# Merging the token stages and the attention of one half of the tokens with those of the other in each engine's program

## The edit

Token stages 1 to 5 and attentions 1 to 4 are cut by halves of the tokens. Each engine's program for them is made by two generators, one for attention and one for token stages, which yield a planned time ahead of each piece of work; `together` always takes the piece with the earlier time. The order is so fixed when the program is built, and the engines still work through it in order. Attention (s, half 0) is planned beside token stage (s, half 1), and attention (s, half 1) beside token stage (s + 1, half 0). The top-k attention stays one run of 8 units. Stages 0, 5 (self), 6 and 7 are as before.

```diff
+TILE_US = 1.75
+PHASE_US = {"proj": 3.6, "residual": 2.5, "norm": 2.5, "spread": 2.5, "down": 14.0, "q": 4.5, "qkv": 11.5}
+UP_US = {"gelu": 19.0, "gelu_tanh": 15.0, "swiglu": 31.0}
+UNIT_US = {"cross": 7.0, "window": 5.5, "topk": 19.0}
+def together(*lanes):
+    due = []
+    for lane in lanes:
+        at = next(lane, None)
+        if at is not None:
+            due.append([at, lane])
+    while due:
+        first = min(range(len(due)), key=lambda n: (due[n][0], n))
+        at = next(due[first][1], None)
+        if at is None:
+            due.pop(first)
+        else:
+            due[first][0] = at
...
-            act_attention(act, 0)
-            for s in range(1, STAGES):
-                act_token(act, s)
-                if s + 1 < STAGES:
-                    act_attention(act, s)
+            act_self(act, 0)
+            together(attentions(act_self_end, act_short, act_topk, act), tokens(act_token, act))
+            act_self(act, 5)
```

```diff
+            banks = (2, 3) if s in MIDDLE else (2, 3, 0, 1)
...
+                    for m in range(FT):
+                        yield tile_at(it, m)
+                        n = it["lin"] + m
+                        act.wait_ge(lin_full, n + 1)
+                        func = {"gelu_tanh": ACT.Gelu_apprx_tanh, "gelu": ACT.Gelu, "swiglu": ACT.Silu}[how]
+                        nc.scalar.activation(h[:, m, 0:W], ps[:, bank(n), 0:W], func, bias=bias_col(bname, m)).then_inc(bank_free(n), 1)
...
+                cols = W if kind == "cross" and e == E - 1 else CW
+                nc.scalar.activation(probs_cross[n % NR][:, 0:cols], ps[:, PS_EXP + n % 2, 0:cols], ACT.Exp, scale=SCALE).then_inc(exp_done, 1)
```

More of the change, by code:

```diff
@@ new lines, with phase_us, phases_of @@
+UP_US = {"gelu": 19.0, "gelu_tanh": 15.0, "swiglu": 31.0}
+UNIT_US = {"cross": 7.0, "window": 5.5, "topk": 19.0}
+BEGIN_US, END_US, LOAD_US = 6.0, 4.0, 3.0
+def phase_us(ph):
+    return UP_US[ph[3]] if ph[0] == "up" else PHASE_US[ph[0]]
+def phases_of(st):
+    phases = [("proj", *st["proj"]), ("residual", st["ln"])] if st["proj"] else [("norm", st["ln"])]
+    phases.append(("spread", st["ln"]))
+    if st["mlp"]:
+        up_w, up_b, kind, dn_w, dn_b, gate = st["mlp"]
+        phases += [("up", up_w, up_b, kind), ("down", dn_w, dn_b, gate), ("residual", st["ln2"])]
+        if st["ln2"]:
+            phases.append(("spread", st["ln2"]))
+    if st["out"]:
+        phases.append(st["out"])
+    return phases
@@ L184, in __init__ @@
         self.stages = []
-        self.xt_last_product = []
-        self.h_last_product = []
+        self.xt_done = []
+        self.uses = []
+        used = [0] * 8
         for s, st in enumerate(TOKEN_STAGES):
             chunks = CHUNKS[s]
[L189 to L192, removed]
-            else:
[L194 to L202, removed]
-            items = []
[L204 to L266, removed]
@@ new lines, in __init__, with take, number_spread @@
+            latest = {}
+            banks = (2, 3) if s in MIDDLE else (2, 3, 0, 1)
+            def take(count):
+                for _ in range(count):
+                    bank = banks[len(self.uses) % len(banks)]
+                    self.uses.append((bank, used[bank]))
+                    used[bank] += 1
+                n["lin"] += count
+                return n["lin"] - count
+            def number_spread(it):
+                it["lin"] = take(KT)
+                it["xt"] = n["xt"]
+                n["xt"] += 1
+                latest[it["c"]]["spread"] = it
@@ new lines, in __init__ @@
+            for m, it in enumerate(items):
+                kind, c = it["kind"], it["c"]
+                mine = latest.setdefault(c, {})
+                it["early"] = kind == "spread" and m > 0 and items[m - 1]["kind"] == "qkv"
+                if kind in ("proj", "down"):
+                    it["lin"] = take(2)
+                    which = "added0" if kind == "proj" else "added1"
+                    n[which] += it["nt"]
+                    it["added"] = n[which]
+                    it["norm"] = (n["ln"], it["norm"][0]) if it["norm"] else None
+                    if kind == "down":
+                        it["up"] = mine["up"]
+                if kind in ("residual", "norm"):
+                    if it["spec"][1]:
+                        it["ln"] = n["ln"]
+                        n["ln"] += 1
+                        mine["ln"] = it["ln"]
+                    else:
+                        it["store"] = n["store"]
+                        n["store"] += 1
+                if kind == "spread":
+                    it["ln"] = mine["ln"]
+                    if not it["early"]:
+                        number_spread(it)
+                if kind == "up":
+                    it["spread"] = mine["spread"]
+                    it["normed"] = mine["ln"] + 1
+                    it["lin"] = take(FT * (2 if it["spec"][3] == "swiglu" else 1))
+                    self.xt_done.append(n["lin"])
+                    it["h"] = n["h"]
+                    n["h"] += 1
+                    mine["up"] = it
+                if kind in ("q", "qkv"):
+                    it["spread"] = mine["spread"]
+                    qw = it["w"] if wide(ATTENTION[s]) or s > 5 else min(it["w"], max(0, OWN - it["t0"] * P))
+                    it["tiles"] = [("q", k, qw) for k in range(KT) if qw]
+                    if kind == "qkv":
+                        it["tiles"] += [("k", k, it["w"]) for k in range(KT)]
+                    it["lin"] = take(len(it["tiles"]))
+                    it["split"] = n["split"]
+                    n["split"] += len(it["tiles"])
+                    if kind == "qkv":
+                        following = items[m + 1] if m + 1 < len(items) else None
+                        if following and following["kind"] == "spread" and s == 0:
+                            latest[following["c"]]["ln_of_spread"] = True
+                            number_spread(following)
+                        it["values"] = take(it["nt"] // 2)
+                    self.xt_done.append(n["lin"])
@@ L508, in bias_col_head_last, with bank, bank_free, wait_emptied @@
             return bias_cols_hl[:, c:c + 1]
[L510 to L516, removed]
+        def bank(n):
+            return order.uses[n][0]
+        def bank_free(n):
+            return lin_free[bank(n)]
+        def wait_emptied(eng, n):
+            eng.wait_ge(bank_free(n), order.uses[n][1] + 1)
+        def lin_wait(pe, n):
+            if order.uses[n][1]:
+                pe.wait_ge(bank_free(n), order.uses[n][1])
+        def uses_until(s, c):
+            return max(it.get("values", it["lin"] + len(it["tiles"]) - 1) + (it["nt"] // 2 if "values" in it else 1)
+                       for it in order.stages[s] if it["kind"] in ("q", "qkv") and it["c"] <= c)
+        def token_banks_free(eng, s, c):
+            for b in range(4):
+                count = sum(bank_ == b for bank_, _ in order.uses[:uses_until(s, c)])
+                if count:
+                    eng.wait_ge(lin_free[b], count)
+            if s == 0:
+                eng.wait_ge(kc_hi_ready, KC_TILES)
+                eng.wait_ge(vc_ready, 2 * len(KV))
+        def lin_end(s, kind=None):
+            ends = [it["lin"] + {"proj": 2, "down": 2, "spread": KT}.get(it["kind"], 0) for it in order.stages[s]
+                    if "lin" in it and it["kind"] in ((kind,) if kind else ("proj", "down", "spread"))]
+            if not kind:
+                ends += [uses_until(s, len(CHUNKS[s]) - 1)] if TOKEN_STAGES[s]["out"] else []
+            return max(ends)
+        def out_item(s, c):
+            return next(it for it in order.stages[s] if it["kind"] in ("q", "qkv") and it["c"] == c)
+        def splits_until(s, c):
+            it = out_item(s, c)
+            return it["split"] + len(it["tiles"])
         def wait_stored(sp, uses):
@@ L913, in before, with tile_at, context_banks_free @@
+        def tile_at(it, m):
+            return it["at"] + TILE_US * (m + 1)
+        def context_banks_free(pe):
+            for b in range(4):
+                pe.wait_ge(lin_free[b], sum(bank_ == b for bank_, _ in order.uses[:uses_until(0, 1)]))
         def before(s, per_stage):
@@ new lines, in hand_on_queries @@
+        def hand_on_queries(sp, s, it):
+            a = ATTENTION[s]
+            n, sn, w = it["lin"], it["split"], it["tiles"][0][2]
+            for at, part, pairs in Q_RUNS:
+                if part == 0:
+                    wait_emptied(sp, n)
+                else:
+                    sp.wait_ge((mid_ready, lo_ready)[part - 1], sn + 1)
+                for pair in range(at, at + pairs):
+                    dst = q_view(a, 0)[at * HD + pair - at:(at + pairs) * HD:pairs, :, :].rearrange("p j t -> p (j t)")
+                    sp.dma_start(dst, split[sn % SPLITS][0:HG * HD, part, 0:w]).then_inc(q_loaded[0], 16)
@@ new lines, in pool_token @@
+        def pool_token(pool, s):
+            for it in order.stages[s]:
```

(134 more changed lines are left out.)

1749 lines of the change are left out of this document (893 added, 856 removed).

## The program it belongs to

```python
# layer 0
x = x + gate_sa * (self_attention(mod(_ln(x))) @ sa_proj_w + sa_proj_b)
x = x + (cross_attention(_ln(x), context, context_mask) @ ca_proj_w + ca_proj_b)
x = x + gate_ff * (jax.nn.gelu(mod(_ln(x)) @ fc1_w + fc1_b, approximate=False) @ fc2_w + fc2_b)
# layer 1
x = x + g_msa * window_attention(mod(_ln(x)))           # windows of 128 tokens
x = x + g_mca * topk_cross_attention(mod(_ln(x)), ctx)  # softmax over the 16 largest of 154 scores
x = x + g_mlp * (jax.nn.silu(a) * b @ w_m2 + b_m2)      # a, b: the halves of mod(_ln(x)) @ w_m1 + b_m1
# layer 2: cross attention to another context, layer 3: as layer 0, with tanh GELU
```

## The kernel as it stood

| | before |
|---|---|
| median of 3 runs | 1119.5 us |
| profiled execution | 1109.18 us, span of its slowest core 1107.4 us |
| TensorE (PE) busy | 963.6 us, 87% of the span |
| VectorE (DVE) busy | 654.1 us, 59% |
| ScalarE (ACT) busy | 527.2 us, 48% |
| GpSimd (POOL) busy | 260.3 us, 24% |
| chain that ended last | PE 60%, DVE 16%, issue 8%, DMA 6%, ACT 5% |

### One profiled run, no edit

One profiled execution on the slowest core, in us unless ns is written; L12 is line 12 of the kernel. 1 busy time (PEld: TensorE's weight loads), 2 busy tenths in 40 slices (PEclk: granted clock), 3 DMA queues, 4 the chain that ended last, 5 costly groups with the idle time before them and its releaser, 6 DMA issues.

```text
span 1107.4 us, 16568 instructions; the slowest of 8 cores (1074.1 to 1107.4 us)
## 1 busy us (share of the span) xinstructions
PE 963.6 (87%) x5536; PEld 471.6 (43%) x5536; DVE 654.1 (59%) x1916; ACT 527.2 (48%) x926; POOL 260.3 (24%) x324
## 2 busy tenths in 40 slices
PE   4888999999977799977879999999999798899577
PEld 2532233332422366655534444454646234434235
DVE  6987788884464331465488979942113665674321
ACT  2525566667534531435467857831111365347232
POOL 5412805300110330212143325612000111210020
PEclk9879899999978899968868959978888689889757
DMA  7563302000066000296032010000000420550110
GB/s 243 166 152 112 34 23 83 8 1 1 14 178 130 20 1 0 70 229 193 10 110 62 26 44 2 2 1 0 1 0 15 134 69 4 169 141 2 43 34 10
DMA packets 46663, 70.17 MB, mean 63 GB/s; under 512 B 13930, under 2 KB 35058, under 8 KB 45810
## 3 DMA queue, kind: packets, MB, share of 16 engines
q1 hardware_dynamic: 45346, 68.81, 23.0%
q10 hardware_dynamic: 1232, 0.30, 0.1%
HBM read 52.46 MB, written 14.62 MB: 61 GB/s over the span
## 4 chain that ended last, share of the span: by engine, by line
PE 60%; DVE 16%; issue 8%; DMA 6%; ACT 5%; SPq 3%; POOL 1%; ACTq 0%; DVEq 0%; POOLq 0%
PE ps L737 9%; PE ps L719 9%; PE ps L1288 7%; PE ps L1365 6%; PE ps L1323 5%; DMA work<-work 4%; PE ps L749 3%; PE ps L1404 3%; DVE work L1844 2%; DVE work L1841 2%; PE ps L1615 2%; PE ps L1616 2%; SPq L1055 2%; ACT work L1705 2%; PE ps L1537 2%
## 5 line engine op out<-in xcount | busy, mean ns | idle before, releaser
L1705 ACT ACTIVATE work<-ps 128x1024 f32<-128x1024 f32 (+1 forms) x232 | 222.0, 982 | 165.7 <-PE ps L1365 54.1
L1841 DVE TENSOR_REDUCE work<-ps 128x1 f32<-128x512 f32 x320 | 212.4, 689 | 44.4 <-PE ps L1288 42.5
L1288 PE MATMUL ps<-work 96*128 96x512 bf16 x320 | 132.6, 419 | 9.3 <-DVE work L1841 7.9
L643 POOL TENSOR_TENSOR work<-work,minus_half 128x2 f32<-128x2 f32 (+1 forms) x36 | 27.2, 756 | 439.7 <-DVE work L855 439.7
L737 PE MATMUL ps<-work,weights 128*128 128x512 f32 (+1 forms) x224 | 104.4, 633 | 2.7 <-ACT work L778 2.7
L1844 DVE TENSOR_REDUCE work<-ps 128x2 f32<-128x308 f32 x144 | 62.5, 475 | 60.6 <-PE ps L1293 58.2
L1323 PE MATMUL ps<-work 98*128 98x512 bf16 x256 | 78.4, 388 | 4.9 <-DMA work<-work 3.4
L881 DVE TENSOR_TENSOR x<-x,ps 128x512 f32<-128x512 f32 (+1 forms) x34 | 21.7, 638 | 102.9 <-PE ps L719 102.6
L1365 PE MATMUL ps<-work,v_ones 128*32 128x256 f32 (+1 forms) x960 | 80.5, 409 | 0.6 <-ACT work L1705 0.6
L1288 PEld LDWEIGHTS ps<-work 96*128 96x128 bf16 x320 | 31.2, 98 | 103.9 <-DVE work L1841 77.5
L1254 POOL TENSOR_TENSOR work<-work 128x308 f32<-128x308 f32 x64 | 53.6, 837 | 92.7 <-ACT work L1758 77.0
(11 more groups left out here) (136 smaller groups left out, 1594.6 us busy)
## 6 DMA issues: line engine op xcount, KB each, us to landing
q_parts<-work SPq DMA_DIRECT2D x20, 384.0 KB, 2.8
work<-q_parts SPq DMA_DIRECT2D x37, 192.0 KB, 3.5
work<-q_parts SPq DMA_DIRECT2D x37, 128.0 KB, 3.3
k_parts<-work SPq DMA_DIRECT2D x12, 384.0 KB, 2.6
work<-k_parts SPq DMA_DIRECT2D x24, 192.0 KB, 3.5
work<-k_parts SPq DMA_DIRECT2D x24, 128.0 KB, 3.3
work<-q_parts SPq DMA_DIRECT2D x37, 64.0 KB, 3.1
weights<-in_L_xcond_w_ada SPq DMA_DIRECT2D x1, 2304.0 KB, 8.8
```

The costliest lines, as they stand in the source:

```text
L1288: last = nc.tensor.matmul(dst, qs[0:R_PAIRS, j, t * P:(t + 1) * P], k_cols(a, u, R_PAIRS, j, kh * CW, CW), start=True, stop=True)
L1705: nc.scalar.activation(dst, src, ACT.Exp, scale=SCALE).then_inc(exp_done, 1)
L1841: ins_ = nc.vector.tensor_reduce(rows_max[:, j, t, kh:kh + 1], src, AX.X, ALU.max)
```

## On the chip

The kernel now needs 17.7% more time.

The kernel after takes 1315.99 us, the median of 4 runs (1310.83 to 1366.48), beside 1119.47 us for the kernel before: 1.177 times as long, 95% interval 1.168 to 1.185. The forecast was 1100 us. In some executions of any kernel one die has a lower clock and takes some per cent longer: ratios and the medians of the table of experiments leave those out (the serial kernel with top-k's old output steps had no others), medians in the expectations keep them.

The account below looks back on a forecast made before the run. TensorE was taken to bound the kernel where the change acts. From 1119.5 us, 36 us of recovered idle time was subtracted and 16 us of table loads added: 1099.5, say 1100 us, range 1052 to 1152 us.

Parts of the forecast that it names:

- mixing takes back about half of some 72 us of idle TensorE time, 36 us: First to second self attention: at most 50.5 us idle plus about 22 us ahead; about half recovered, 36 us.
- The fill and drain of the halves: Each attention becomes two runs with a fill and drain each; a reason to expect only about half the gain.
- the missing other half beside the norm: A half's residual, norm and spread no longer has the other half's beside it; a reason for only about half.
- its matmuls stay: TensorE in the mixed stretch: only idle time can be taken back, at most some 72 us; the matmuls remain.
- 82 us of table loads mostly hide, 16 us on the path: Token stages 2 and 4: 32 activations, two loads each, 82 us of ScalarE; 0.5 us each exposed, 16 us.
- ScalarE's need in a tile, 3.9 us: Per up tile: 2.57 us for two loads and about 0.65 us each for one SiLU and one Exp.
- TensorE's 3.6 us beside it: Per up tile: about 2.05 us of matmuls plus about 1.5 us of attention work between two tiles.
- The other side, 1158 us: Written order makes table loads hold up both lanes: 1119.5 - 36 + 75, about 1158 us; chance of slower 0.23.
- bound by VectorE: Top-k stage: VectorE is the limit at 19.53 of 20 us, leaving TensorE only 1.3 us idle.

Follow-up runs that it names:

- the serial kernel with top-k's old output steps: Kernel after with lanes one behind the other, attention halves as one run, PSUM banks given back, top-k outputs at the kernel before's steps: 1234.8 us, ratio 1.119.

## Looking back

### Why the prediction was wrong

It forecast 1100 us in a range of 1052 to 1152 us; the kernel takes 1316 us. The main cause of the measured outcome is what the change gave up to make room for mixing: with all of it given up, and token stages and attention (the two lanes) still one behind the other, the kernel already took 1.158 times as long as the kernel before (1287 us beside 1115 us), of 1.177 in all. The largest part of that is the alternation of the two chunks' phases within a token stage: with that alone taken from the kernel before, it takes 1.093 times as long (1210 us beside 1105 us). Table loads are the second cause, 47 to 54 us. Mixing itself gave back 25 us.

Ordered as one path from before to after, each ratio measured against the kernel before on the same chip:

- chunks in turn: 1.093
- token stages on two PSUM banks, single buffers, 512-column exponentials, and top-k with one bank pair and its outputs at earlier steps: 1.133
- attentions cut in halves: 1.158
- lanes mixed, with no table for GELU and SiLU: 1.135
- the tables, which is the kernel after: 1.177

Each price holds for its place in this order. In the kernel after, for one, TensorE waits for the norms only 14 us, as the other lane's work covers them, where the kernel with the chunks in turn waits 51 us.

**That mixing takes back about half of some 72 us of idle TensorE time, 36 us.** This is the step that failed. The 72 us were read rightly (75 us of idle time from token stage 1 to 5), but in place of falling by 36 us they rose to 196 us. The 36 us were subtracted from the time of the kernel before, as if mixing had been added to it. The prediction named the fill and drain of the halves and the missing other half beside the norm, and let them only shrink a gain; as costs of their own they stood at nothing. Measured, a chunk's residual, norm and spread leave TensorE waiting about 4 us, 13 times, 51 us in all, where the alternating kernel waits 1 us, and running the attention's halves as one took some 27 us off.

That mixing gave 25 us, not far from 36, is luck, for it gave them in another way. Between the kernel with the lanes one behind the other (1287 us) and the mixed one with no tables to load (1262 us), TensorE's idle time did not fall: 246 to 254 us, mean of the eight cores. Its waits for the norms went from 52 to 14 us, but those for top-k's exponentials from 30 to 44 us, and other waits grew too. What fell was its busy time for the same matmuls, 1028 to 998 us, as its clock went from 0.816 to 0.835.

**That its matmuls stay, and so its busy time.** They stayed in number, but not in time. From stage 1 to stage 5 TensorE was busy 629 us against 565 us, at 0.78 of its clock against 0.85. Taking the alternation away, which changes no matmul, took the clock there to 0.80. In the kernel after TensorE had 9.3 us of work from 660 to 680 us and then ran at 0.50, 1.2 GHz, until 740 us, though it was busy for over 18 us of each 20. The Trainium skill, page "TensorE: Matmul & The Clock Gate", section "A second HAM failure mode: psum-queue depth-cycling", says that frequent small pauses between groups of matmuls can make the clock go back and forth. In line with it is a top-k stage in which TensorE waited 36.5 us in 20 pauses, at 0.74 and 0.77 in two windows of 20 us.

**That 82 us of table loads mostly hide, 16 us on the path.** The count was nearly right: 63 loads against 7 before, 56 x 1.283 = 72 us of ScalarE. What hid was far less than forecast: with no table to load for GELU and SiLU, the kernel was 47 to 54 us faster, 1.5 to 1.7 us for each of the 32 activations instead of 0.5 us. This is the second term that was mis-sized. The estimate of ScalarE's need in a tile, 3.9 us, was low, as a tile took 4.4 to 4.7 us where it was looked at, with the row copies and waits between. TensorE's 3.6 us beside it was computed at full overlap, while both lanes wait in one written order; how the miss divides between the two was not measured.

**The other side, 1158 us, from loads alone.** It had the mechanism of the loads, but put them at 75 us where 47 to 54 us were measured, and it too began from the kernel before with 36 us taken off. Even all 72 us of loads on top of the kernel before would make 1192 us, and 1316 us was measured.

**Not in the prediction at all: top-k.** It was taken as bound by VectorE and so as unchanged; it went from 158 to 287 us (median of the cores), part of it with token work beside it. One bank pair for its transposes, put alone into the kernel before, took the stage to 188 us and the kernel up by 1.8%, 20 to 23 us. In the kernel with the lanes one behind the other, the halves as one and the banks given back, outputs at earlier steps made ScalarE wait 2 us in each unit and the stage take 210 us; at the old steps it took 161 us and the kernel 44 us less. In the mixed kernel those steps took the stage from 287 to 262 us and the kernel nowhere (1.178 against 1.177), so how much the bank pair and the steps cost there is open. So is why giving the banks back alone did not help (1275 us against 1249 us).

### What to carry to other kernels

Before two lanes of work are mixed, count what the mix replaces. Here the old order already overlapped two chunks, and giving that up cost about four times what the new overlap returned (104 and 25 us). Subtract an expected gain only from a kernel that has already paid for it. Keep functions of different ScalarE tables out of each other's stretches, or gather them into one run: alternating with exponentials they cost 1.5 to 1.7 us each, of 2.57 us for two loads. In a pipelined stage with little slack, the steps at which a unit's output is copied and turned can be worth 44 us. Look for waits that repeat once a unit.

### What the runs showed of the hardware

Idle time of TensorE came with longer busy time for the same matmuls. Taking the alternation away added 44 us of idle time from token stage 1 to 5 (119 against 75 us) and 39 us of busy time, as the granted clock went from 0.85 to 0.80. The whole change added 121 us and 64 us there, so the proportion is not fixed. Nor does a clock below 1.00 by itself tell of waits: the kernel before stood at 0.81 from 780 to 820 us with TensorE busy for all of the 40 us. In top-k, waits of up to 5 us for late exponentials, 34 us in all on the slowest core, went with a mean clock of 0.70 and a stage of 210 us; with 14 us of them it was 0.83 and 161 us. A table load took 1283 ns in every case, whichever table it brought.
